# Feed-forward block placed in the first attention's gaps, its quantisers' intermediates in PSUM, in a fused two-layer transformer kernel

**Profile.** The page is one execution under the profiler, slowest core; times in us unless marked ns, Lnnn a source line. Parts: engine busy times, 40 slices in busy tenths (PEclk is TensorE's granted clock), DMA queues, the critical chain, the costliest instruction groups (busy, mean ns, idle before and its releaser), DMA issues.

```text
span 278.4 us, 5533 instructions; the slowest of 8 cores (275.0 to 278.4 us)
## 1 busy us (share of the span) xinstructions
PE 232.7 (84%) x2103; PEld 161.9 (58%) x2103; DVE 218.5 (78%) x490; ACT 139.6 (50%) x268; POOL 107.9 (39%) x107
## 2 busy tenths in 40 slices
PE   1879979989896887528859969999987999899993
PEld 0433433333343573215638757878676989789992
DVE  6887767899987699989989797778886676567554
ACT  2437756788874646523545546454532252442320
POOL 5714171000011002588988888787775000100000
PEclk9999968999998999957997999999999999999998
DMA  5999900000000000000000000000000000000000
GB/s 108 246 200 186 308 28 1 4 1 3 3 1 0 4 1 0 0 0 1 2 0 2 0 4 2 0 2 2 0 2 2 2 5 0 0 2 19 0 0 21
DMA packets 9961, 8.10 MB, mean 29 GB/s; under 512 B 3600, under 2 KB 8784, under 8 KB 9936
## 3 DMA queue, kind: packets, MB, share of 16 engines
q1 hardware_dynamic: 9504, 7.74, 11.5%
q10 hardware_dynamic: 432, 0.02, 0.1%
HBM read 7.46 MB, written 0.26 MB: 28 GB/s over the span
## 4 chain that ended last, share of the span: by engine, by line
PE 50%; DVE 26%; issue 7%; POOL 7%; ACT 6%; DMA 2%; SPq 1%; ACTq 0%; DVEq 0%
PE bank L1052 44%; DVE left L956 3%; DVE left L939 3%; DVE fsum L932 2%; DVE fmin L925 2%; POOL left L537 2%; POOL left L528 2%; POOL left L530 2%; DVE right L759 2%; ACT right L625 2%; PE bank L1297 2%; DVE xn L795 1%; DMA left<-in_L_attn_W_o_u 1%; DVE fmax L926 1%; DVE right L747 1%
## 5 line engine op out<-in xcount | busy, mean ns | idle before, releaser
L1052 PE MATMUL bank<-right 128*32 128x256 f32 (+3 forms) x496 | 53.9, 371 | 6.8 <-DMA right<-NMT 2.2
L831 DVE TENSOR_REDUCE NM<-bank 128x1 f32<-128x512 f32 x64 | 40.7, 683 | 9.4 <-PE bank L1052 9.3
L1052 PEld LDWEIGHTS bank<-right 128*32 128x32 f32 (+2 forms) x496 | 20.3, 105 | 36.6 <-issue 11.8
L625 ACT ACTIVATE right<-bank 128x512 f32<-128x512 f32 x64 | 34.6, 595 | 10.3 <-PE bank L1052 10.2
L537 POOL TENSOR_TENSOR left<-left,frec 128x1024 f32<-128x1024 f32 x16 | 30.6, 1910 | 4.8 <-DVE frec L933 4.7
L669 ACT ACTIVATE left<-left 128x1024 f32<-128x1024 f32 x16 | 16.9, 1057 | 29.8 <-POOL left L530 29.8
L1052 PE MATMUL bank<-right,w 128*128 128x256 f32 x128 | 30.6, 382 | 0.3 <-DVE right L1018 0.3
L1052 PE MATMUL bank<-left,right 128*32 128x128 f32 x672 | 21.7, 275 | 5.4 <-DVE left L939 5.3
L710 ACT ACTIVATE right<-bank 128x256 f32<-128x256 f32 x32 | 12.2, 384 | 26.5 <-PE bank L1052 21.7
L1018 DVE TENSOR_TENSOR right<-right,bank 128x256 f32<-128x256 f32 x32 | 13.3, 420 | 15.3 <-ACT right L710 15.1
L1052 PEld LDWEIGHTS bank<-left,right 128*32 128x32 f32 x672 | 17.4, 110 | 13.4 <-DVE left L939 10.4
(11 more groups left out here) (209 smaller groups left out, 433.4 us busy)
## 6 DMA issues: line engine op xcount, KB each, us to landing
w<-in_L_ffn_W SPq DMA_DIRECT2D x2, 1024.0 KB, 11.9
left<-in_L_attn_Wq SPq DMA_DIRECT2D x1, 512.0 KB, 6.1
left<-in_L_attn_Wk SPq DMA_DIRECT2D x1, 512.0 KB, 7.0
wv<-in_L_attn_Wv SPq DMA_DIRECT2D x1, 512.0 KB, 5.2
wo<-in_L_attn_Wo SPq DMA_DIRECT2D x8, 64.0 KB, 4.8
right<-NMT SPq DMA_DIRECT2D x32, 1.0 KB
left<-in_L_wmod SPq DMA_DIRECT2D x1, 384.0 KB, 7.6
xin<-in_L_attn_x SPq DMA_DIRECT2D x1, 256.0 KB, 4.1
```

Source lines behind the costliest of these rows:

```text
L625: nc.scalar.activation(PT[:, 2 * (q % 2):2 * (q % 2) + 2, x, :], bank[3 + p % 3][:, :].rearrange("p (c t) -> p c t", c=2), ACT.Exp, scale= ...
L831: nc.vector.tensor_reduce(NM[:, i, h:h + 1], bank[u % 3][:, :], AX.X, ALU.max, negate=True).then_inc(S["s1_red"], 1)
L1052: return nc.tensor.matmul(o, l, r, start=start, stop=stop)
```

**Old kernel.**

| what | value |
|---|---|
| time, median of 3 runs (lowest to highest) | 278.97 us (278.11 to 279.94) |
| the profiled execution's own time | 280.46 us |
| its span on the slowest core | 278.4 us |
| busy, share of the span: PE, DVE, ACT, POOL | 84%, 78%, 50%, 39% |

**Computes.**

```python
# layer 0: softmax attention, 16 heads of 8, low-rank weights
h = layernorm(x) * (1 + ca) + sa
x = x + ga * attention(h)
# layer 0: feed-forward with block-16 FP4 quantisation of all operands, I = 352
h = layernorm(x) * (1 + cb) + sb
def fp4_quant_dequant(v):                # blocks of 16 along the last dim
    scale = max(max|v| / 6, 1e-12)
    return GRID[searchsorted(MID, |v / scale|)] * sign(v) * scale   # GRID 0 .5 1 1.5 2 3 4 6
gate, up = q(h) @ q(w_gate).T, q(h) @ q(w_up).T
x = x + gb * (q(silu(gate) * up) @ q(w_down).T)
# layer 1: linear attention, 16 heads of 64
h = layernorm(x) * (1 + ca) + sa
q, k, v = heads(h @ Wq), heads(h @ Wk), heads(h @ Wv)
qf, kf = (max(concat(softmax(t @ K), softmax(-t @ K)), eps) for t in (q, k))
x = x + ga * (causal linear attention of qf, kf, v) @ Wo
# layer 1: 8 experts of width 256, the top 2 weighted
```

**Modification.**

- Orders: the whole path of tile 0 up to the gate and up products, the hidden product and the first quantiser pass goes into the list of the first attention; the second half's input quantiser moves into steps 1 to 3 of the second attention, tiles 2 and 3's gate and up products into steps 3 and 4, and their hidden quantisers into steps 5 to 9. `prep` is ordered turn, turn, fold, fold for the first halves of the query and key weights, then the same for the second halves.
- The weight quantiser's last three passes go from VectorE to GpSimd.
- silu(g) becomes (tanh(g/2) + 1) * g / 2: one ScalarE and two VectorE instructions.
- The second input quantiser and the hidden quantisers of tiles 1 to 3 keep their intermediates in a PSUM bank (`quantize_psum`), and one of their steps is a ScalarE Relu.
- The residual is added by TensorE (identity matmul into the same accumulation), and the norm reads PSUM; ScalarE copies the sum back to SBUF.

The diff, cut to its core:

```diff
-PREP = [("raw_turn", n) for n in range(4)] + [("raw_fold", n) for n in range(4)]
+PREP = [(name, n) for pair in ((0, 2), (1, 3)) for name in ("raw_turn", "raw_fold") for n in pair]
...
+            order += [("cols1", 0), ("gates1", 0), ("gate_wo1", 0)] + [("quant_w", n) for n in range(FIRST_QUANT, QUANT_STEPS)]
...
-    out0 = [("out0_turn", 0), ("out0", 0), ("out0_add", 0), ("norm_f", 0), ("scale_f", 0)] + [("quant_x", n) for n in range(QUANT_STEPS)]
-    late = [("quant_w", n) for n in range(FIRST_QUANT, QUANT_STEPS)] + [("late", n) for n in range(len(LATE))] + [("gate0", 0)]
+    quant = [("quant_x", n) for n in range(QUANT_STEPS)]
+    tail = [[("out0_turn", 0)], [("late", 0)], [("out0", 0), ("late", 1)], [("late", 2), ("gate0", 0)], [("out0_add", 0), ("norm_f", 0)],
+            [("scale_f", 0)], quant[0:3], quant[3:4], quant[4:6], quant[6:7], quant[7:8], quant[8:9]]
     while done[0] < pairs:
         second(1)
-        if late:
-            order.append(late.pop(0))
-        if done[0] > pairs // 2 + 8 and out0:
-            order.append(out0.pop(0))
-    order += late + out0
+        if tail:
+            order += tail.pop(0)
+    order += [("turn_x", 0), ("gate_up", 0)]
+    second(2)
+    order += [("act_gate", 0)]
+    while done[0] < pairs + 4:
+        second(1)
+    order += [("hidden", 0), ("quant_h", 0)]
     while done[0] < pairs + 10:
         second(1)
-    return order + [("turn_x", 0)]
+    return order
...
+    prep = [("prep", n) for n in range(len(PREP))]
+    quant = [("quant_h", n) for n in range(1, QUANT_STEPS)]
+    order = prep[0:2] + quant[0:2] + [("out0_turn", 1)] + prep[2:3] + [("gate_up", 1)] + quant[2:4] + [("out0", 1)] + prep[3:4] + [("act_gate", 1)] + quant[4:]
+    order += [("out0_add", 1), ("norm_f", 1), ("turn_h", 0)] + prep[4:5] + [("down", 0)] + prep[5:]
+    return order + [("norm_a", 0), ("scale_a", 0), ("turn_a", 0), ("copy_x", 0), ("scale_f", 1), ("hidden", 1)]
...
+PSUM_STEPS = 8
...
+def steps(name, tile, lo, hi):
+
+    return [(name, QUANT_STEPS + PSUM_STEPS * (tile - 1) + n) for n in range(lo, hi)]
+
+
+LATER = {0: ([], steps("quant_h", 1, 0, 3), steps("quant_h", 1, 3, 5) + [("round_up", 0), ("ones1", 0)]),
+         1: ([], steps("quant_h", 1, 5, 8) + [("turn_h", 1)], steps("quant_x", 1, 0, 3)),
+         2: ([], [("down", 1), ("norm_a", 1)], steps("quant_x", 1, 3, 5) + [("round_up", 1)]),
+         3: ([("scale_a", 1), ("copy_x", 1), ("turn_a", 1)], steps("quant_x", 1, 5, 8) + [("turn_x", 1)], [("gate_up", 2), ("act_gate", 2)]),
+         4: ([], [("hidden", 2), ("gate_up", 3), ("act_gate", 3)], [("hidden", 3)]),
+         5: ([], steps("quant_h", 2, 0, 3), steps("quant_h", 2, 3, 5) + [("round_up", 2)]),
+         6: ([], steps("quant_h", 2, 5, 8) + [("turn_h", 2)], [("down", 2), ("norm_a", 2)]),
+         7: ([("scale_a", 2), ("copy_x", 2), ("turn_a", 2)], [], steps("quant_h", 3, 0, 2)),
+         8: ([], steps("quant_h", 3, 2, 5) + [("round_up", 3)], []),
+         9: ([], steps("quant_h", 3, 5, 8) + [("turn_h", 3)], [("down", 3), ("norm_a", 3)]),
+         10: ([("scale_a", 3), ("copy_x", 3), ("turn_a", 3)], [], [])}
...
         LATE_BANKS = [bank[1], bank[2]]
-        FFN_BANKS = ((1, 2, 6), (3, 4, 7), (1, 2, 7), (3, 4, 7))
-        PREP_BANKS = [bank[5], bank[0]]
+        FFN_BANKS = ((1, 2, 6), (1, 2, 7), (3, 4, 7), (3, 4, 7))
+        PREP_BANKS = [bank[3], bank[4]]
+        X_BANKS = (bank[0], bank[3])
+        ROUND_BANKS = {("x", 1): bank[4], ("h", 1): bank[6], ("h", 2): bank[7], ("h", 3): bank[7]}
...
+            def quant_w(n):
+
+                if n < FIRST_QUANT:
+                    return
+                qv, qc, qt = (t.rearrange("p (b k) -> p b k", k=BLK) for t in quant_w_scratch)
+                pool.wait_ge(S["nm_ready"], n - FIRST_QUANT + 4)
+                if n == FIRST_QUANT:
+                    pool.wait_ge(S["wm_ready"], 1)
+                    step(nc.gpsimd.tensor_tensor(qt, qc, qv, ALU.add))
+                elif n == FIRST_QUANT + 1:
+                    step(nc.gpsimd.tensor_tensor(qv, qt, qc, ALU.subtract))
+                else:
+                    nc.gpsimd.tensor_tensor(wq4.rearrange("p (b k) -> p b k", k=BLK), qv,
+                                            scale[:, 0:WCOLS // BLK].unsqueeze(2).broadcast_to([P, WCOLS // BLK, BLK]), ALU.mult).then_inc(S["wq_ready"], 1)
...
+            def act_gate(i):
+
                 act.wait_ge(S["gu_ps"], i + 1)
                 if i >= 2:
                     act.wait_ge(S["hh_ready"], i - 1)
-                nc.scalar.activation(sg[:, i % 2, :], bank[FFN_BANKS[i][0]][:, 0:I0], ACT.Silu).then_inc(S["sg_ready"], 1)
+                nc.scalar.activation(sg[:, i % 2, :], bank[FFN_BANKS[i][0]][:, 0:I0], ACT.Tanh, scale=0.5).then_inc(S["th_ready"], 1)
+
+            def round_up(q):
+
+                act.wait_ge(S["qe_ready"], q + 1)
+                e = exponents(ROUNDED[q][0])
+                nc.scalar.activation(e, e, ACT.Relu, scale=MAGIC, bias=less_magic[:, :]).then_inc(S["qr_ready"], 1)
+
+            def copy_x(i):
+
+                act.wait_ge(S["xn_a"], i + 1)
+                nc.scalar.copy(xb0[:, i, :], bank[FFN_BANKS[i][2]][:, 384:384 + C]).then_inc(S["xb_ready"], 1)
...
+                if handed is not None:
+                    nc.vector.tensor_scalar(qc, qc, 1.0, magic, ALU.max, ALU.mult).then_inc(handed, 1)
+                    yield
+                    return
...
+            def quantize_psum(kind, i, src, dst, nb, ready, at=0):
+
+                q, n = ROUNDED.index((kind, i)), nb * BLK
+                b = ROUND_BANKS[(kind, i)]
+                v = b[:, 0:n].rearrange("p (b k) -> p b k", k=BLK)
+                amax_b, scale_b, inv_b = (b[:, o:o + nb] for o in (384, 416, 448))
+                kept, e = scale[:, at:at + nb], exponents(kind).rearrange("p (b k) -> p b k", k=BLK)
+                wide = lambda t: t.unsqueeze(2).broadcast_to([P, nb, BLK])
+                m = mark(nc.vector.tensor_reduce(amax_b, src, AX.X, ALU.max, apply_absolute_value=True))
+                yield
+                dve.wait_ge(S["dve_step"], m)
+                nc.vector.tensor_scalar(kept, amax_b, 1.0 / 6.0, EPS_Q, ALU.mult, ALU.max)
+                m = mark(nc.vector.tensor_scalar(scale_b, amax_b, 1.0 / 6.0, EPS_Q, ALU.mult, ALU.max))
+                yield
+                dve.wait_ge(S["dve_step"], m)
+                m = mark(nc.vector.reciprocal(inv_b, scale_b))
+                yield
+                dve.wait_ge(S["dve_step"], m)
+                m = mark(nc.vector.scalar_tensor_tensor(v, src, 1.0 - 2.0 ** -22, wide(inv_b), ALU.mult, ALU.mult))
+                yield
+                dve.wait_ge(S["dve_step"], m)
+                nc.vector.tensor_scalar(e.bitcast(I32), v.bitcast(I32), 0x7F800000, None, ALU.bitwise_and).then_inc(S["qe_ready"], 1)
+                yield
+                dve.wait_ge(S["qr_ready"], q + 1)
+                m = mark(nc.vector.scalar_tensor_tensor(v, e, MAGIC, v, ALU.add, ALU.add))
+                yield
+                dve.wait_ge(S["dve_step"], m)
+                m = mark(nc.vector.scalar_tensor_tensor(v, v, -MAGIC, e, ALU.add, ALU.subtract))
+                yield
+                dve.wait_ge(S["dve_step"], m)
+                nc.vector.tensor_tensor(dst, v, wide(kept), ALU.mult).then_inc(ready, 1)
                 yield
...
             def hidden(i):
-                dve.wait_ge(S["sg_ready"], i + 1)
-                nc.vector.tensor_tensor(hh[:, i, :], sg[:, i % 2, :], bank[FFN_BANKS[i][1]][:, 0:I0], ALU.mult).then_inc(S["hh_ready"], 1)
+                gate, up = FFN_BANKS[i][:2]
+                dve.wait_ge(S["th_ready"], i + 1)
+                step(nc.vector.scalar_tensor_tensor(sg[:, i % 2, :], sg[:, i % 2, :], 1.0, bank[gate][:, 0:I0], ALU.add, ALU.mult))
+                nc.vector.scalar_tensor_tensor(hh[:, i, :], sg[:, i % 2, :], 0.5, bank[up][:, 0:I0], ALU.mult, ALU.mult).then_inc(S["hh_ready"], 1)
 
             def quant_h(k):
-                i = k // QUANT_STEPS
-                if k % QUANT_STEPS == 0:
+                i, n = (0, k) if k < QUANT_STEPS else (1 + (k - QUANT_STEPS) // PSUM_STEPS, (k - QUANT_STEPS) % PSUM_STEPS)
+                if n == 0:
                     dve.wait_ge(S["hh_ready"], i + 1)
                     blocks = lambda t: t[:, i].rearrange("p (b k) -> p b k", k=BLK)
-                    under_way["h"] = quantize(blocks(hh), blocks(hq2), P, I0 // BLK, quant_h_scratch, S["hq2_ready"])
+                    if i == 0:
+                        under_way["h"] = quantize(blocks(hh), blocks(hq2), P, I0 // BLK, quant_h_scratch, S["hq2_ready"])
+                    else:
+                        dve.wait_ge(S["xb_ready"], i)
+                        dve.wait_ge(S["hT_a"], i)
+                        under_way["h"] = quantize_psum("h", i, blocks(hh), blocks(hq2), I0 // BLK, S["hq2_ready"])
                 next(under_way["h"])
 
-            def down_add(j):
-                dve.wait_ge(S["dn_ps"], j + 1)
```

(76 more changed lines are left out.)

39 lines of the change are left out of this document (17 added, 22 removed).

**After the run.** The edit cost 6.9% of the run time.

The kernel became slower: 298.81 us median (298.01 to 299.20, 4 runs) against 279.12 us (278.11 to 279.94, 4 runs), a ratio of 1.069 with a 95% interval of 1.066 to 1.073. That is 19.7 us more. In some executions of any of these kernels the cores of one die run at a lower clock and take some per cent longer; the ratios leave these out.

The account below looks back on a forecast made before the run. VectorE was taken to bound the stretch from the first attention's end to mid-second; -6.5 - 3 + 3.5 = -6 us, from 279 to 273, perhaps another 1 from the earlier norm and denser matmuls: 272 us, range 265 to 279.

Parts of the forecast that it names:

- the later nine units: Second attention's last nine feature units, 56.5 us before: sixteen added quantiser passes partly fill VectorE's waits, costing about 3.5 us.
- First unit at 103 us: Start of the second attention's first feature unit: from 109.78 to about 103 us by an earlier hidden quantiser, 6.5 us gained.
- Units 0 to 6 in 32 us: First to seventh feature unit, 35.5 us before: GpSimd becomes the limit, some 32 us, 3 us gained.
- Passes in PSUM at 0.55 us: Quantiser passes with PSUM intermediates: about 0.55 us each, against 2.18 us with GpSimd running before.
- The rival named in the prediction: Second attention's loop: slow PSUM passes or rounding stalls; 0.6 us more per pass adds 9.6, ending at 282; slower given 0.08.
- Experts unchanged: Experts after the second attention: bound by TensorE, they only start earlier.

**Why the prediction was wrong.**

The forecast was 272 us, with 265 to 279 as its range, and it put a chance of 8% on slower. Measured were 298.8 us against 279.1, 6.9% slower.

**The main cause.** The change's new order puts the last stages of token tiles 2 and 3 (end of the hidden quantiser, transpose, down product, norm, norm transpose) inside single steps of the second attention, each directly in front of the step's own matmuls in TensorE's queue. At tile 2 TensorE waits 4.4 us for VectorE's last pass and 2.3 us for the norm, and its granted clock stands at 0.50 for over 12 us; at tile 3 it waits 4.3 and 2.7 us. From the seventh to the last of the second attention's 16 feature units (units 6 to 15) the kernel took 77.0 us instead of 56.5, which is all of the loss. With the old order and only operations changed (tanh form of silu, PSUM intermediates) the time was 278.9 us, ratio 1.000: the operations tested there do not cost it. With 36 matmuls of unused result in those waits the changed kernel took 290.5 us: some 8 of the 19.7 us are the half clock. The rest is nearly all waiting: with the waits filled, TensorE's own work from unit 6 to 15 took 55.2 us against 53.9 before, and its waits with what filled them 12.9 us against 2.6. With most quantiser passes of those tiles left out the kernel took 291.4 us, and with both 291.1: shorter waits and filled waits remove largely the same part.

**The step that failed** is the one on the later nine units, which were to take 3.5 us more: "what does not fit into VectorE's waits costs about 3.5 us". It measured 20.5 us, and 14.2 of them stayed with seven VectorE instructions of each of the two tiles' quantisers left out. The step counted VectorE's passes and took the loop through mask, maxima, GpSimd, exponential and division as the only path. It left out that TensorE runs its list in order. A transpose that waits for VectorE holds back the attention's matmuls behind it; the norm then waits for the down product behind those; and the next step's first matmuls wait for the norm. The loop before had these stages of a tile spread over steps, with other work between. The step also priced no fall of TensorE's clock, though the kernel before shows one: from 115 to 130 us, with a wait of 7.7 us in it, its granted clock was 0.66.

**First unit at 103 us: it came at 107.1**, 2.7 us earlier than before instead of 6.5. The hidden product of tile 0 could not start before 93.4 us, after 5.5 us in which VectorE stood idle for the gate product and its tanh, its quantiser ended at 98.8 and not near 95 to 96, and the last weight-folding step ended at 104.9.

**Units 0 to 6 in 32 us: they took 36.2.** That PSUM intermediates shorten this stretch is borne out: the old order with them took 31.8 against 35.5. But it has no second input quantiser in this stretch, which the forecast counted, so that its 31.8 us lie near the 32 does not confirm the sum. In the changed kernel unit 4 to 5 alone took 10.4 us (5.3 before), since the gate and up products of tiles 2 and 3 now stand in TensorE's queue there, the first of them at half clock (2.7 us for four matmuls, 1.35 for the second).

**Passes in PSUM at 0.55 us: right**, 0.53 beside a running GpSimd. With the wide intermediate back in SBUF the same passes took 0.99 and 1.25 us and the kernel 306.1, 7.3 us more. The rival named in the prediction, passes that stay slow or a loop stalled by the rounding step, is not what happened: ScalarE's rounding (143.34 to 143.93 us) ran beside VectorE's minimum and maximum, and VectorE went on to the next pass at 144.40 without idling.

**Experts unchanged: right.** From unit 15 to the end 76.3 us, 76.7 before. In other orders this stretch took 74.8 to 78.2 us, the long ones with a fall of the clock just behind unit 15.

**What stays open.** Some 11 us are left with filled waits, nearly all of it waiting; what sets the length of these waits is not isolated. Leaving the passes out on top took only 1.5 us off the stretch, so it is not mainly VectorE's passes. The chains show the handoffs from the down product through norm, GpSimd, scale, copy and transpose (2.2 us from the first statistic to the transpose) and VectorE held until the down product ends. No run took these handoffs away, and the fill has a cost of its own, so their share was argued from the chains and not isolated. Moving the stages by one step gave only 1 to 3 us of time (4.2 and 6.3 us from unit 6 to 15, part of it lost again behind unit 15), as waits of 1.5 to 3.2 us remained or moved to the next transpose. What the rounding step on ScalarE, the residual on TensorE and the weight quantiser on GpSimd are worth was not tried alone, so that they have no part in the loss is not shown by a run; of the residual the trace shows 0.39 us of TensorE for a tile, 0.63 at half clock.

**What to carry to other kernels.**

Before threading a side chain into a loop, follow each of its handoffs in the queue of every engine it touches: work placed in front of the loop's own instructions must have its input ready when the queue gets there, one step or more after the producer. Price a gap on TensorE with the slow matmuls behind it as well as with its own length; here each was worth 8 to 11 us. Look behind the loop too, since a remedy inside it can be lost to a fall of the clock further on. Work saved on the engine that looks busiest gains nothing where a wait between engines sets the pace: VectorE lost 11.9 us of work here, and the kernel took 19.7 us longer.

**What the runs showed of the hardware.**

- Idle stretches of 2.2 and 3.2 us in front of a transpose, not only the one of 4.4 us, were followed by matmuls at the 1.2 GHz level (behind the first, eight transposes in 1.9 us instead of 1.04). The length of the gap does not decide it alone: behind 2.16 us in the kernel before (at 164.3 us) the granted clock stayed at 1.00, and behind 2.67 us in the changed kernel (at 183.9 us) eight transposes still took 1.06 us before the clock fell. Once down, it stood at 0.50 for over 12 us where more gaps followed, and for some 3 us where TensorE had work without a gap. Adding work raised the mean granted clock from 108 to 215 us from 0.82 to 0.94.
- A VectorE pass that writes to PSUM is not safe from GpSimd if both wide inputs lie in SBUF: value times reciprocal still took 2.18 us there (old order, PSUM intermediate), and 0.52 beside a running GpSimd with the reciprocal in PSUM. The Trainium skill's page "SBUF — State Buffer", section "Who interferes with whom", states that a VectorE instruction with two SBUF inputs contends with a GpSimd instruction that reads SBUF, and one with at most one such input does not outside the two-port modes. The traces agree.
